# The first stage of a fused attention and FFN kernel: the order of VectorE's and the loads' work, and GpSimd as converter

### Which function is being tuned?

```python
x = x + attn(cond(x, idx, cond_weights), scales, qw_q, qw_k, qw_v, qw_o)
x = x + ffn(cond2(x, ...), W_base, b_base, W_router, A, B)      # x: [32, 64, 1024]

def cond(x, condition, weights):            # one 64 x 64 matrix for each of 32 batches
    return jnp.einsum('bct,bcd->bdt', x, weights[condition])

def attn(h, ...):                           # 32 query heads, 8 key/value heads, HD = 128, causal
    q = h @ ((qw_q - 8) * repeat(scales_q, 128))     # weights: int32 that hold 4 bits, groups of 128 rows
    k = h @ ((qw_k - 8) * repeat(scales_k, 128))
    v = h @ ((qw_v - 8) * repeat(scales_v, 128))
    q, k = rope(q), rope(k)
    ctx = softmax(causal(q @ k.T / sqrt(HD))) @ v
    return ctx @ ((qw_o - 8) * repeat(scales_o, 128))

def ffn(x, ...):                            # x @ W_base.T + b_base + top-2 LoRA experts
    ...
```

### What was edited?

- VectorE: the maxima of chunks 2 and 3 are taken in four quarters, one a round (rounds 3 to 6 and 11 to 14), and the chunk's scale in rounds 7 and 15; before they were taken whole in rounds 5 and 13. The scale inversions and ratios of the projections come before the first chunk's eight splits, not behind them. `score_factors` moves into round 18, the fourth rotation into round 20 with its high part on VectorE (before ScalarE). The maxima of base weights 0 to 3 move from rounds 20 to 23 into step 0, `a_max` and the wait for the zeroed y from the end and the start of step 0 into step 1.
- GpSimd: eight of the ten first pieces of int32 weights are converted here, not on ScalarE, between the partition maxima of the chunks. y is zeroed in pieces of 128 x 512, eight for each chunk, the last of which signals; before in one instruction of 128 x 4096 for each chunk.
- Loads: the scales come before the first chunk of x, chunk 3 of x one round of loads earlier, and the rest of the first group's output weights before the stage of A and base weights 5 to 7.

```diff
...
             def load_x(c):
                 sp.dma_start(y[:, CT * c:CT * (c + 1), :],
                              x[CH * c:CH * (c + 1), :].rearrange("(i p) n -> p i n", p=P)).then_inc(x_in[c], 16)
+            def load_scales(g):
+                src = s_q_cols[ds(g * HD, HD), :]
+                if not isinstance(g, int):
+                    sp.wait_ge(S["sc_step"], g * 4)
+                sp.dma_start(sc_raw[:, :], src).then_inc(S["sc_raw_in"], 16)
+
+            load_scales(0)
             load_x(0)
 
             def load_piece(g, i):
...
                     dst = int_first[:, p, :] if p < 8 else int_stage[p % 2]
                     sp.dma_start(dst.rearrange("p (k n) -> p k n", k=4), int_source(0, p)).then_inc(int_first_in[b], 16)
 
-            def load_scales(g):
-                src = s_q_cols[ds(g * HD, HD), :]
-                if not isinstance(g, int):
-                    sp.wait_ge(S["sc_step"], g * 4)
-                sp.dma_start(sc_raw[:, :], src).then_inc(S["sc_raw_in"], 16)
-
 
             sp.wait_ge(S["idx_in"], 16)
             sp.wait_ge(S["wc_zero"], 1)
...
                     load_cond(sp, i, 0, c)
                     if c >= ACT_CHUNKS:
                         load_cond(sp, i, 1, c)
-                if c + 1 < NC:
+                if c in (0, 1):
                     load_x(c + 1)
                 if c == 0:
-                    load_scales(0)
                     for dst, src in ((cos_t, rope_cos), (sin_t, rope_sin), (mask_t, neg_mask), (id32, ident32)):
                         sp.dma_start(dst[:, :], src).then_inc(S["consts_in"], 16)
                 if c < len(INT_BATCHES):
...
                 if c == 1:
                     load_piece(0, 0)
                     load_piece(0, 1)
+                    load_x(3)
             load_out_scales(0)
             load_wo(0, 0)
             load_wo(0, 1)
             sp.wait_ge(S["w_ready"], PIECES)
-            for k in range(WB_STATS):
+
+            def load_wb(k):
+                sp.dma_start(wb_stage[k % 5], w_base_t[P * k:P * (k + 1), :]).then_inc(wb_in[k % 5], 16)
+
+            for k in range(5):
                 if k == 3:
                     sp.wait_ge(S["int_ready"], INT_PIECES)
-                if k >= 5:
-                    sp.wait_ge(S["wb_read"], k - 4)
-                sp.dma_start(wb_stage[k % 5], w_base_t[P * k:P * (k + 1), :]).then_inc(wb_in[k % 5], 16)
+                load_wb(k)
+            for t in range(2, KT):
+                load_wo(0, t)
             sp.wait_ge(S["wb_read"], 4)
             sp.dma_start(a_stage.rearrange("p (k n) -> p k n", k=KT), a_t.rearrange("(k p) n -> p k n", p=P)).then_inc(S["a_in"], 16)
+            for k in range(5, WB_STATS):
+                load_wb(k)
             for dst, src in ((b2_t, b2.partition_broadcast(P)), (w2_t, w2), (bs_t, b_sess), (ids_t, ids_rep),
                              (len_t, len_rep), (seq_t, seq_rep), (row_t, row_of), (tt_t, t_of), (tri_t, tri),
                              (wr_t, w_router_t.rearrange("(k p) e -> p k e", p=P))):
...
             at[0] = 1024
             load_stats(w_sess.rearrange("s (q c) d -> (s q) (c d)", q=16), 512, "stats2_in", spare)
             load_stats(b_sess.rearrange("s (q d) -> (s q) d", q=16), 8, "stats2_in", spare)
-            for t in range(2, KT):
-                load_wo(0, t)
             sp.wait_ge(S["wb_read"], WB_STATS + 1)
             with sp.Fori(1, NKV) as g:
                 for p in range(INT_PIECES):
...
                 gp.wait_ge(S[ready], count)
                 gp.partition_all_reduce(top[:, lo:hi], stat[:, lo:hi], P, MAX).then_inc(S[done], 1)
             over_partitions("stat_w", 1, T_CW, T_S4 + 4, "top_w")
+
+            def first_int(p):
+
+                u, half = p // 2, p % 2
+                batch = [n for n, (lo, hi) in enumerate(INT_BATCHES) if lo <= p < hi][0]
+                gp.wait_ge(int_first_in[batch], 16 * (INT_BATCHES[batch][1] - INT_BATCHES[batch][0]))
+                src = int_first[:, p, :] if p < 8 else int_stage[p % 2]
+                gp.tensor_scalar(w_int[:, u, 4 * half:4 * half + 4, :].rearrange("p k n -> p (k n)"), src, -8.0, None,
+                                 ALU.add).then_inc(S["int_ready"], 1)
+
             for c in range(NC):
                 over_partitions("stat_x", c + 1, T_X + c, T_X + c + 1, "top_x")
+                if c == 1:
+                    gp.wait_ge(S["int_ready"], 2)
+                if c in (1, 2):
+                    for p in ((2, 3, 4, 5, 6), (7, 8, 9))[c - 1]:
+                        first_int(p)
 
             for c in range(NC):
                 gp.wait_ge(S["cond_done"], KT * (c + 1))
                 gp.wait_ge(S["stat_x"], c + 1)
-                gp.memset(y[:, CT * c:CT * (c + 1), :], 0.0).then_inc(S["y_zero"], 1)
+                for i in range(CT):
+                    for half in range(2):
+                        zeroed = gp.memset(y[:, CT * c + i, CH * half:CH * (half + 1)], 0.0)
+                zeroed.then_inc(S["y_zero"], 1)
             over_partitions("stat_wb", 1, T_WB, T_WB + 1, "top_wb")
             over_partitions("stat_c2", 1, T_A, T_W2 + 1, "top_c2")
             over_partitions("stat_c2", 1, T_WS, T_BS + 1, "top_c2")
...
                 dve.wait_ge(x_in[c], 16)
                 absmax(stat[:, T_X + c:T_X + c + 1], y[:, CT * c:CT * (c + 1), :].rearrange("p i n -> p (i n)")).then_inc(S["stat_x"], 1)
 
+            def quarter_max(c, q):
+
+                dve.wait_ge(x_in[c], 16)
+                part = absmax(rmax[:, 0, q:q + 1], y[:, CT * c + q, :])
+                if q == CT - 1:
+                    link(part)
+                    dve.reduce_max(stat[:, T_X + c:T_X + c + 1], rmax[:, 0, 0:CT], X).then_inc(S["stat_x"], 1)
+
             def chunk_scale(c):
 
                 dve.wait_ge(S["top_x"], c + 1)
...
                 dve.scalar_tensor_tensor(out=hid[:, 1, k, t], in0=cond_bank(n)[:, :], scalar=col(SH + c),
                                          in1=hid[:, 0, k, t], op0=ALU.mult, op1=ALU.subtract).then_inc(S["cond_split"], 1)
 
-            for n in range(KT):
-                cond_lo(n)
             scales_inverted(0)
             unit_ratios(0, 0, 3)
             unit_ratios(0, 3, NU)
+            for n in range(KT):
+                cond_lo(n)
             chunk_max(1)
             chunk_scale(1)
 
...
 
                 def first_out_scales(what, n):
                     out_scales(what, n)
+                    if what == "rope" and n < 4:
+                        wb_max(n)
                     if what == "end":
                         wb_max(4)
+
+                def first_nothing(what, n):
+                    if what == "rope" and n == 4:
+                        dve.wait_ge(S["y_zero"], NC)
                         a_max()
-
-                def first_nothing(what, n):
                     if what == "end":
                         for k in range(5, WB_STATS):
                             wb_max(k)
...
                 rope_cos((0, 0), u)
                 rope_sin((0, 0), u)
                 rope_add((0, 0), u)
-                if u in (0, 1, 2):
-                    rope_high((0, 0), u)
+                rope_high((0, 0), u)
                 rope_split((0, 0), u)
 
             for r in range(ROUNDS):
                 if r == 8:
                     dve.wait_ge(S["consts_in"], 64)
                 cond_lo(KT + r)
-                if r == 5:
-                    chunk_max(2)
+                if 3 <= r < 7:
+                    quarter_max(2, r - 3)
+                if r == 7:
                     chunk_scale(2)
                 if r == 10:
                     dequant_scale(0, 0)
                     dequant_scale(0, 1)
                     dequant_split(0, 0)
                     dequant_split(0, 1)
-                if r == 13:
-                    chunk_max(3)
+                if 11 <= r < 15:
+                    quarter_max(3, r - 11)
+                if r == 15:
                     chunk_scale(3)
-                if r in (8, 12, 16):
+                if r == 18:
+                    score_factors()
+                if r in (8, 12, 16, 20):
                     first_rope(r // 4 - 2)
-                if r >= 20:
-                    wb_max(r - 20)
-            score_factors()
-            first_rope(3)
-            dve.wait_ge(S["y_zero"], NC)
             group(0, first=True)
             with dve.Fori(1, NKV - 1) as g:
                 group(g)
...
                     if j < KT - 1:
                         rescale((0, 0), u, j)
                 cond_high(KT + r)
-                if r % 4 >= 2 and r < 16:
-                    first_int(2 + 2 * (r // 4) + r % 4 - 2)
                 if r == 10:
                     act.wait_ge(S["w_scales_ready"], 1)
                     dequant_hi(0, 0)
                     dequant_hi(0, 1)
-            rope_high((0, 0), 3)
             group(0, first=True)
             with act.Fori(1, NKV - 1) as g:
                 group(g)
```

### Where does the old version spend its time?

The page is one execution under the profiler, slowest core; times in us unless marked ns, Lnnn a source line. Parts: engine busy times, 40 slices in busy tenths (PEclk is TensorE's granted clock), DMA queues, the critical chain, the costliest instruction groups (busy, mean ns, idle before and its releaser), DMA issues.

```text
span 1846.4 us, 36934 instructions
## 1 busy us (share of the span) xinstructions
PE 1736.1 (94%) x13418; PEld 951.3 (52%) x13418; DVE 1535.0 (83%) x2590; ACT 1382.0 (75%) x2341; POOL 60.1 (3%) x50
## 2 busy tenths in 40 slices
PE   5789999999999999999999999999999978999989
PEld 4545555554555455555555554555555645555544
DVE  5889999898989898988998898989898888766642
ACT  3658888988888889888888888898988775343310
POOL 0200000000000000000000000000000001111100
PEclk8899999999999999999999999999999999999999
DMA  7430121020103010301111011103013111100001
GB/s 224 137 89 1 47 47 47 2 78 5 47 1 81 2 47 13 70 14 36 34 48 41 9 49 34 47 2 80 2 56 106 47 58 58 69 35 24 32 27 46
DMA packets 118568, 87.45 MB, mean 47 GB/s; under 512 B 11868, under 2 KB 110564, under 8 KB 118372
## 3 DMA queue, kind: packets, MB, share of 16 engines
q1 hardware_dynamic: 117732, 84.73, 15.6%
q10 hardware_dynamic: 640, 0.13, 0.0%
HBM read 76.45 MB, written 8.39 MB: 46 GB/s over the span
## 4 chain that ended last, share of the span: by engine, by line
PE 54%; DVE 23%; issue 7%; ACT 2%; DVEq 1%; DMA 0%; SPq 0%; ACTq 0%
PE pj L1665 7%; PE pj L1667 6%; PE sbk L2055 5%; PE tp L1677 4%; PE sa L2055 4%; PE sa L1730 4%; PE sbk L1730 4%; PE sa L1732 3%; PE sbk L1732 3%; DVE y L812 3%; DVE work L749 3%; DVE work L751 3%; PE cx L1714 2%; PE ex L1665 2%; PE ex L1667 2%
## 5 line engine op out<-in xcount | busy, mean ns | idle before, releaser
L1330 ACT ACTIVATE pj<-pj,ratio 128x512 f32<-128x512 f32 x865 | 577.5, 687 | 91.2 <-PE pj L1667 85.1
L1665 PE MATMUL pj<-hid,wts 128*128 128x512 f16 x1024 | 392.8, 384 | 40.2 <-ACT pj L1330 12.8
L1667 PE MATMUL pj<-hid,wts 128*128 128x512 f16 x1024 | 391.1, 382 | 0.0
L1339 ACT ACTIVATE sbk<-sbk,wts 128x512 f32<-128x512 f32 x384 | 262.8, 684 | 29.8 <-PE sbk L1732 24.2
L1339 ACT ACTIVATE sa<-sa,wts 128x512 f32<-128x512 f32 x384 | 262.0, 682 | 9.9 <-PE sa L1732 9.8
L1665 PEld LDWEIGHTS pj<-hid,wts 128*128 128x128 f16 x1024 | 100.0, 98 | 205.7 <-ACT pj L1330 79.2
L1677 PEld LDWEIGHTS tp<-wts,hid 128*128 128x128 f16 x3072 | 182.9, 98 | 31.7 <-issue 3.5
L1677 PE MATMUL tp<-wts,hid 128*128 128x128 f16 x3072 | 193.7, 220 | 0.5
L1330 ACT ACTIVATE ex<-ex,ratio 128x512 f32<-128x512 f32 x193 | 130.4, 676 | 13.0 <-PE ex L1667 12.9
L1667 PEld LDWEIGHTS pj<-hid,wts 128*128 128x128 f16 x1024 | 100.8, 98 | 74.9 <-issue 1.6
L739 DVE SCALAR_TENSOR_TENSOR work<-pj,ratio,cos_t 128x512 f32<-128x512 f32 x128 | 95.7, 748 | 40.3 <-PE pj L1667 31.4
(11 more groups left out here) (250 smaller groups left out, 3031.8 us busy)
## 6 DMA issues: line engine op xcount, KB each, us to landing
wts<-qo_d SPq DMA_DIRECT2D x64, 256.0 KB, 3.3
y<-x_d SPq DMA_DIRECT2D x7, 2048.0 KB, 8.2
wts<-qq_d SPq DMA_DIRECT2D x35, 256.0 KB, 3.5
int_even<-qq_d SPq DMA_DIRECT2D x29, 256.0 KB, 2.9
out_d<-y SPq DMA_DIRECT2D x11, 512.0 KB, 2.6
work<-qv_d SPq DMA_DIRECT2D x16, 256.0 KB, 6.7
work<-sv_d SPq DMA_DIRECT2D x16, 256.0 KB, 8.3
hid<-wb_d SPq DMA_DIRECT2D x4, 1024.0 KB, 8.9
```

What stands on the lines that cost most here:

```text
L1330: act.activation(unit_bank[u][:, :], unit_bank[u][:, :], ACT.Copy, scale=ratio[:, KT * u + j:KT * u + j + 1]).then_inc(u_scaled[u], 1)
L1339: act.activation(out_bank[t % 2][:, :], out_bank[t % 2][:, :], ACT.Copy, scale=o_ratio[:, REP * t + h:REP * t + h + 1]).then_inc(o_scaled[ ...
L1665: mm(bank[:, :], w_int[:, u, j, :], hid[:, 0, j, CH * c:CH * (c + 1)], start=j == 0, stop=False, skip_group_check=True)
L1667: mm(bank[:, :], w_int[:, u, j, :], hid[:, 1, j, CH * c:CH * (c + 1)], start=False, stop=True, skip_group_check=True).then_inc(u_done[u], 1)
```

### What were the times without the change?

| | |
|---|---|
| median of three runs | 1843.86 us (1843.82 to 1848.16) |
| profiled execution, its own time | 1848.45 us |
| its span | 1846.4 us |
| PE busy | 1736.1 us (94%) |
| DVE busy | 1535.0 us (83%) |
| ACT busy | 1382.0 us (75%) |
| POOL busy | 60.1 us (3%) |

### What happened to the run time?

New time over old: 1.0015, so close to no change.

The changed kernel takes 1847.36 us (median of 20 runs, 1843.11 to 1849.26), the kernel before 1843.85 (20 runs, 1840.94 to 1848.16): a ratio of 1.0015, 95% interval 1.0009 to 1.0022. By the medians it is 3.5 us slower (by the means, 1847.0 and 1844.2, which agree with the ratio, 2.8), where 9 us less were forecast. The profiled execution took 1847.76 us, its span is 1845.9.

What follows compares the result with a forecast made beforehand. No engine is full in the head; TensorE waits for VectorE and ScalarE. A gain of 15 us, less 4.8 for base maxima and 1 to 2 for held casts, leaves about 9: 1835.0 us expected, between 1828 and 1841.

Steps and rivals of the forecast that it cites:

- the sum: Head, from 50.3 us on: VectorE still owes some 38 us, so step 0 can start near 89 to 92 us instead of 106.4.
- eight conversions: Head: the change lifts eight conversions off ScalarE; no separate cost was given for them on GpSimd.
- The held cast: Casts that still meet GpSimd's work were to cost 1 to 2 us of the gain.
- its rival: Pieces don't help; GpSimd's 32 pieces and eight conversions hold VectorE's casts in head and step 0; time stays 1843 us; 0.17 within 0.3%.
- The first stall: TensorE's 4.47 us wait at 61.3 us, said to follow a whole-chunk maximum of 4.41 us that puts VectorE behind until 61 us.
- some 38 us: VectorE's work from 50.3 us: 16 splits at 0.66, four rotations at 4.3, 2.7 dequantization, 4.5 quarters, 3 scalars.
- the 15 us: Gain claimed at the start of step 0, near 89 to 92 instead of 106.4 us, before later costs.
- What the base maxima give back: Four base maxima, 4.8 us, come back in step 0, where VectorE is busy 19.09 of 20 us and sets the pace.

### Why was the prediction wrong: three costs ahead of VectorE's queue that the sum had at nothing or too low?

The main cause: the change makes VectorE's queue shorter in the head, but three of its other parts keep that queue from starting early or stop it on the way. They are GpSimd's conversions, the load of x chunk 3 moved in front of chunk 2's matrices, and GpSimd's zeroing directly behind a partition maximum. With all three undone and the rest of the change kept, the kernel took 1838.06 us, 0.9966 of the kernel before (0.9952 to 0.9979); with all three in, 1847.36, or 1.0015 (1.0009 to 1.0022).

Two places in the traces are used as marks: where step 0 begins (TensorE's first matmul of it, at 104.71 us before and 102.71 in the changed kernel), and ScalarE's copy of step 2's value block (at 185.14 us before, at 187.10 in the changed kernel).

- **The conversions were booked as free.** The prediction said that eight conversions are lifted off ScalarE, and gave their new place no price. On GpSimd one takes 1.56 us (0.62 on ScalarE), and between a partition maximum and a conversion GpSimd stands idle for 10.8 us with the data there. TensorE waits 6.60 us for the piece that the first query unit needs, and runs its next matmuls at the lower of its two levels (0.63 us for one instead of 0.38). A small conversion in the first 10 us left the pause at 10.5 us. With two conversions put in front of a partition maximum, that maximum began 9.6 us behind them: the pause comes at each change between the two, either way. It was 5.8 to 7.6 us in quiet stretches and in the first 10 us, and 9.2 to 10.8 beside the 2 MB loads of the later chunks; that the loads make it longer is not shown. Zeroing behind a maximum began at once. The Trainium skill, in GPSIMD Engine Reference, Instruction dispatch, states that the first call to a freshly loaded kernel pays a load of about 6 us that the profile shows no instruction for. The pauses of 5.8 to 6.1 us here are of that size, the others longer, and that these pauses are such loads no run here shows.

- **The loads were left out of the sum.** The prediction had VectorE's queue ready at 50.3 us, where it was ready before. But moving x chunk 3 forward on SyncE's queue puts 2 MB ahead of the eight small loads of chunk 2's matrices; with ScalarE converting again, their issue ended at 52.4 us instead of 48.9, and the first product of chunk 2 began at 54 us instead of 50.5. This hid behind the conversions: in that kernel TensorE waited 8.62 us for the matrices, and the gain was only 1.96 us at the value copy of step 2 (1845.79 us, ratio 1.0003, 0.9992 to 1.0013). With the load put back as well it gained 1.8 more (1842.95 us, ratio 0.9990, 0.9981 to 0.9999).

- **The held cast was sized at 1 to 2 us, and was 5.6.** The cast of the third rotation to f16 meets GpSimd's zeroing of y. The prediction named this as its rival: the cast had waited for the last of three zeroing instructions, not for the next boundary, so pieces need not help. They did not: the cast took 5.99 us, where it took 4.63 before and takes 0.43 alone. With zeroing after that cast, step 0 began 4.0 us earlier and the kernel took 1842.42 us (0.9979 to 1.0002 of before). The rest of that rival did not come: no cast ran beside a conversion, and none was held in step 0. The Trainium skill, in SBUF — State Buffer, Who interferes with whom, has it that a VectorE cast can contend with GpSimd for a shared pair of ports, and that whoever issues first has the pair for the whole instruction while the other blocks. The hold agrees. Its length doesn't: it lasted over 12 instructions where the burst followed a partition maximum at once, and one boundary (0.55 to 0.57 us for the cast) where the burst began 5 us later. The measurement decides. Why the order makes that difference stayed open.

- **The first stall was put down to the wrong work.** The prediction blamed TensorE's wait of 4.47 us at 61.3 us on VectorE's maximum over a whole chunk, 4.41 us. With the maximum cut into quarters, and all three costs gone, 3.92 us of that stall were there still. In the changed kernel ScalarE waits there 3.54 us for the dequantization, which stands on VectorE behind a rotation. The quarters fill idle time; they don't remove this wait.

- **The work in VectorE's queue was sized about right.** The sum had some 38 us of it from 50.3 us on, and VectorE at step 0 by 89 to 92 us instead of 106.4. It got there at 102.53 in the changed kernel and at 93.25 with the three costs undone, 13.2 of the 15 us. In that kernel VectorE was busy for 36.6 us of this stretch. But it could start only at 52.4 us, as the first product of chunk 2 waited for its matrices even so, and stood idle for some 4 us behind that, mostly for ScalarE. The sum had no term for either.

- **What the base maxima give back was sized about right.** 4.8 us were set down for them in step 0. From VectorE's first instruction of step 0 to the value copy of step 1 it was 34.3 us before and 39.4 in the changed kernel, 5.1 more. Putting the maxima back in the rounds made that stretch 3.9 us shorter and let VectorE begin it 4.7 us later, and moved the value copy of step 2 by nothing. With VectorE full on both sides of the border, where they stand was worth nothing here.

Together: VectorE is at step 0 3.9 us earlier instead of 15, and step 0 is 5.1 us longer, so step 1 is 1.2 us late and step 2 2.0. The time grew by 3.5 by the medians (2.8 by the means); the rest was not located.

### What carries over to other kernels?

Work that moves to an idle engine is not free: price the one instruction there, its neighbours on that engine (here, each change between a partition maximum and a conversion cost GpSimd 6 to 11 us that no row shows as work), and who waits for it first. When a queue of loads is reordered, look for the small transfers behind the large one: 2 MB moved forward put off the next stage by 3.5 us. And when one part of a change is undone and little moves, look for a second bound of the same size before the part is called harmless: here single parts, undone, gave 2.0 and 4.4 us at the value copy of step 2, putting the load alone back even cost 1.2 (one run), and three together gave 9.8.

### What did the runs show of the hardware that was not expected?

- GpSimd's pause between a partition maximum and a conversion: 10.2 to 10.8 us before a conversion that began by 51 us, 6.9 to 7.6 before one behind 60; 5.8 to 6.1, 9.2 to 9.6 and, in the first 10 us, 6.8 from a conversion to a maximum (counted from the end of the work before it); and none from a maximum to zeroing. The very first maximum of every kernel, behind zeroing, also began about 2 us after its data was there and 6.0 to 6.7 us after the zeroing.
- A VectorE cast beside a run of GpSimd's zeroing: 4.63 us and 5.91 to 6.01 us when the run directly followed a partition maximum (held to its end), 0.55 to 0.57 us when it followed 5 us later or more, 0.43 alone. An addition of two SBUF operands beside the same run stayed at 0.69 us.
- Eight issues of 16 KB loads took 11.0 to 11.2 us, and 12.8 to 14.5 us behind a 2 MB load on the same queue.
